# The causal mask of the row-maximum scores carried in 32 spare rows of the contraction

**Profiler page.** The page is one execution under the profiler, slowest core; times in us unless marked ns, Lnnn a source line. Parts: engine busy times, 40 slices in busy tenths (PEclk is TensorE's granted clock), DMA queues, the critical chain, the costliest instruction groups (busy, mean ns, idle before and its releaser), DMA issues. The chain is left out here.

```text
span 1402.7 us, 19910 instructions
## 1 busy us (share of the span) xinstructions
PE 1236.8 (88%) x6983; PEld 884.9 (63%) x6983; DVE 832.4 (59%) x1637; ACT 635.3 (45%) x1173; POOL 302.7 (22%) x329
## 2 busy tenths in 40 slices
PE   5489999999898686379999899998999999899997
PEld 4355555555353565256666487876887787787886
DVE  5577777777684566612222446467767847746544
ACT  2236556565566343123333234465454645636433
POOL 3313233232222122022221104014011402301100
PEclk9789999999999899579999999999999999999999
DMA  4231312312342042754444645235534412232241
GB/s 167 84 87 44 112 30 69 86 44 84 116 147 90 23 161 110 288 193 149 149 149 134 205 153 172 103 107 188 171 121 151 136 72 97 83 116 70 88 143 38
DMA packets 89553, 165.88 MB, mean 118 GB/s; under 512 B 10672, under 2 KB 51152, under 8 KB 87152
## 3 DMA queue, kind: packets, MB, share of 16 engines
q1 hardware_dynamic: 83136, 143.90, 30.2%
q0 software_dynamic: 6320, 20.71, 5.1%
HBM read 117.13 MB, written 47.19 MB: 117 GB/s over the span
## 5 line engine op out<-in xcount | busy, mean ns | idle before, releaser
L436 DVE TENSOR_REDUCE row_max<-ps_banks 128x1 f32<-128x512 f32 (+3 forms) x352 | 214.5, 637 | 74.2 <-PE ps_banks L588 72.2
L315 ACT ACTIVATE weightsT<-ps_banks 128x512 f32<-128x512 f32 (+1 forms) x352 | 183.0, 563 | 122.2 <-PE ps_banks L606 120.6
L587 PE MATMUL ps_banks<-k_stack,q_stack 96*128 96x256 bf16 (+3 forms) x512 | 141.5, 311 | 17.9 <-DMA k_stack<-k_stack 17.1
L606 PE MATMUL ps_banks<-q_stack,k_stack 98*128 98x256 bf16 (+3 forms) x512 | 128.9, 303 | 12.2 <-DMA q_stack<-maxT 8.8
L244 POOL TENSOR_SCALAR_AFFINE_SELECT weightsT<-weightsT 128x512 f32<-128x512 f32 x128 | 80.0, 638 | 232.5 <-ACT weightsT L315 232.5
L78 PE MATMUL ps_gate<-xc,gate_up_h 128*128 128x512 f32 x240 | 96.7, 403 | 12.4 <-DVE gate_up_l L1533 6.3
L1493 ACT CAST act_h<-act 128x512 fp32r<-128x512 f32 x60 | 37.1, 619 | 150.7 <-DVE act L1649 150.7
L588 PE MATMUL ps_banks<-causal,ident 128*128 128x128 bf16 x512 | 102.0, 225 | 0.0
L1173 PE MATMUL slot_ps_g<-experts,slot_xT 128*128 x376 | 95.3, 397 | 7.4 <-ACT slot_xT L1035 1.3
L78 PE MATMUL ps_up<-xc,gate_up_h 128*128 128x512 f32 x240 | 95.9, 399 | 1.7 <-DVE act L1649 1.7
L616 PE MATMUL ps_banks<-weightsT,v_pad 128*32 128x512 f32 (+3 forms) x1024 | 95.8, 446 | 1.2 <-POOL weightsT L244 1.2
(11 more groups left out here) (249 smaller groups left out, 2616.0 us busy)
## 6 DMA issues: line engine op xcount, KB each, us to landing
slot_y<-slot_y SPq DMA_DIRECT2D x47, 256.0 KB, 2.8
raw_g<-folded_g SPq DMA_DIRECT2D x17, 512.0 KB, 3.2
xc<-xnT SPq DMA_DIRECT2D x8, 1024.0 KB, 9.1
wo_raw<-folded_g SPq DMA_DIRECT2D x16, 512.0 KB, 3.3
experts<-in_experts SPq DMA_DIRECT2D x10, 756.0 KB, 4.2
q_parts<-qkT_parts SPq DMA_DIRECT2D x48, 128.0 KB
q_stack<-q_parts SPq DMA_DIRECT2D x32, 192.0 KB
experts<-in_experts SPq DMA_DIRECT2D x2, 2364.0 KB, 10.7
```

The lines of the kernel that those rows point to most:

```text
L315: nc.scalar.activation(weights(n, j)[:, hs[0]:hs[-1] + 1, 0:w], scoreT_bank(n, r)[:, 0:len(hs) * w].rearrange("p (h n) -> p h n", n=w), AC ...
L436: nc.vector.tensor_reduce(row_max[n % 2][:, at:at + (len(hs) - 1) * TPB + 1:TPB], score_bank(n, k)[:, 0:len(hs) * w].rearrange("p (h n) -> ...
L587: nc.tensor.matmul(out[:, o * w:(o + 1) * w], qs[n % BUF][0:KS, h, i * P:(i + 1) * P], ks[n % BUF][0:KS, 0:w], start=True, stop=False)
L606: last = nc.tensor.matmul(scoreT_bank(n, r)[:, o * w:(o + 1) * w], ks[n % BUF][0:KM, j * P:(j + 1) * P], qs[n % BUF][0:KM, h, j * P:T], st ...
```

**Timings so far.**

- Time, median of 3: 1405.78 us
- The profiled execution: 1404.39 us, span 1402.7 us
- Products of `ps_banks` in attention: 71.6 to about 454 us
- 210 to 270 us, busy of 60 us: TensorE 57.92, VectorE 45.78, ScalarE 35.85, GpSimd 19.76; granted clock 1.00
- Mask products, L588: x512, 102.0 us busy, mean 225 ns
- Scores by query, L587: x512, 141.5 us busy, mean 311 ns
- Scores by key, L606: x512, 128.9 us busy, mean 303 ns
- Row maxima, L436 on VectorE: x352, 214.5 us busy, mean 637 ns
- Exponentials, L315 on ScalarE: x352, 183.0 us busy, mean 563 ns
- Maxima by DMA, L206, issue to landing: min 1.6, median 1.7, max 3.3 us

**Computes.**

```python
qg = q.reshape(b, HKV, G, t, DH)
scores = jnp.einsum('bhgtd,bhkd->bhgtk', qg.astype(jnp.float32), k.astype(jnp.float32)) / math.sqrt(DH)
causal = jnp.tril(jnp.ones((t, t), dtype=bool))
scores = jnp.where(causal[None, None, None], scores, jnp.finfo(jnp.float32).min)
attn = jax.nn.softmax(scores, axis=-1).astype(x.dtype)
ctx = jnp.einsum('bhgtk,bhkd->bhgtd', attn, v)
```

**Modification.** The two stacks get all 128 rows. Rows 96 to 127 hold powers of two, made on the host, whose products add a large negative number above the diagonal and nothing elsewhere. A diagonal block is then one product of 128 rows and 128 columns; the blocks to its left are a product of 96 rows. Since the maxima's rows 96 and 97 overwrite two rows of the mask, two DMAs per head put those back with the head's loads, and a third writes the ones into `k_stack` behind the maxima. The other 30 rows are loaded once for each buffer.

```diff
+def mask_rows():
+    group = P // MASK_ROWS
+    query = np.zeros((MASK_ROWS, P), np.uint32)
+    key = np.zeros((MASK_ROWS, P), np.uint32)
+    power = lambda e: (e + 127) << 7
+    at = [MASK_STEP * (group - 1 - 2 * i) // 2 for i in range(group)]
+    for r in range(MASK_ROWS):
+        key[r, (r + 1) * group:] = power(MASK_FAR) | 0x8000
+        for i in range(group):
+            query[r, r * group + i] = power(at[i])
+            key[r, r * group + i] = power(MASK_OWN - at[i]) | 0x8000
...
-        qs = [sb(f"q_stack{i}", [KM, G, T], BF16) for i in range(BUF)]
-        ks = [sb(f"k_stack{i}", [KM, T], BF16) for i in range(BUF)]
+        qs = [sb(f"q_stack{i}", [P, G, T], BF16) for i in range(BUF)]
+        ks = [sb(f"k_stack{i}", [P, T], BF16) for i in range(BUF)]
...
                 sp.dma_start(ks[b][0:KS, :], dram.k_stack[:, g * DH:(g + 1) * DH, tok]).then_inc(s.qs_in[b], 16)
+                load_mask(b, 0, KM - KS)
+
+            def load_mask(b, lo, hi):
+                sp.dma_start(qs[b][KS + lo:KS + hi, :, :], dram.mask_query[lo:hi, :].unsqueeze(1).to_broadcast([hi - lo, G, T])).then_inc(s.qs_in[b], 16)
+                sp.dma_start(ks[b][KS + lo:KS + hi, :], dram.mask_key[lo:hi, :]).then_inc(s.qs_in[b], 16)
...
                     sp.dma_start(qs[n % BUF][KS + part:KS + part + 1, :, :], maxT[n % 2][part * G * TPB:(part + 1) * G * TPB, :]).then_inc(s.max_in[n % BUF], 16)
+                sp.dma_start(ks[n % BUF][KS:KM, :], dram.ones_rows).then_inc(s.max_in[n % BUF], 16)
...
+            for b in range(BUF):
+                load_mask(b, KM - KS, MASK_ROWS)
             store_parts(0)
...
                 for o, h in enumerate(hs):
-                    nc.tensor.matmul(out[:, o * w:(o + 1) * w], qs[n % BUF][0:KS, h, i * P:(i + 1) * P], ks[n % BUF][0:KS, 0:w], start=True, stop=False)
-                    last = nc.tensor.matmul(out[:, o * w + i * P:(o + 1) * w], m.ident16[:], m.causal[:], start=False, stop=True)
+                    if i:
+                        nc.tensor.matmul(out[:, o * w:o * w + i * P], qs[n % BUF][0:KS, h, i * P:(i + 1) * P], ks[n % BUF][0:KS, 0:i * P], start=True, stop=True)
+                    last = nc.tensor.matmul(out[:, o * w + i * P:(o + 1) * w], qs[n % BUF][:, h, i * P:(i + 1) * P], ks[n % BUF][:, i * P:(i + 1) * P], start=True, stop=True)
```

More of the change, by code:

```diff
@@ L49 @@
 OPENING = NT - len(SIDE_AT)
-CONSTANTS = 14
+CONSTANTS = 8
 LOADS, LOAD = 10, 1512
@@ L56 @@
 EPS = 1e-5
-MASKED = -1.0e30
+MASK_ROWS, MASK_STEP, MASK_OWN, MASK_FAR = 32, 32, -5, 75
 def setup_tables():
@@ L73, in setup_tables @@
     return np.stack([cos, sin], 1)
+def mask_rows():
[9 more added lines that the diff above has]
+            key[r, r * group + i] = power(MASK_OWN - at[i]) | 0x8000
+    rows = np.concatenate([np.tile(query, (1, TPB)), np.tile(key, (1, TPB)), np.full((2, T), power(0), np.uint32)])
+    return (rows[:, 0::2] | rows[:, 1::2] << 16).astype(np.uint32).view(np.float32)
 def split_product(nc, out, wh, wl, xh, xl, first=True, last=True):
@@ L248, in _ @@
             nc.gpsimd.memset(m.ident16[:], 0.0).then_inc(s.const, 1)
-            nc.gpsimd.memset(m.causal[:], 0.0).then_inc(s.const, 1)
             nc.gpsimd.memset(m.eps[:], EPS).then_inc(s.const, 1)
-            pool.wait_ge(s.const, 4)
+            pool.wait_ge(s.const, 3)
             for tile in (m.ident, m.ident16):
@@ L254, in _ @@
                                         pattern=[[-1, P]], channel_multiplier=1).then_inc(s.const, 1)
-            nc.gpsimd.affine_select(out=m.causal[:], in_=m.causal[:], compare_op=ALU.is_ge, fill=MASKED, base=0,
-                                    pattern=[[-1, P]], channel_multiplier=1).then_inc(s.const, 1)
             nc.gpsimd.memset(m.v_pad[:], 0.0).then_inc(s.const, 1)
-            pool.wait_ge(s.const, 8)
+            pool.wait_ge(s.const, 6)
             nc.gpsimd.memset(m.v_pad[:, :, :, DH:DH + 1], 1.0).then_inc(s.const, 1)
[L260 to L263, removed]
             nc.gpsimd.memset(m.router_raw[:], 0.0).then_inc(s.const, 1)
@@ L324, in max_copy @@
                 if n >= 2:
-                    a.wait_ge(s.max_in[(n - 2) % BUF], 32 * ((n - 2) // BUF + 1))
+                    a.wait_ge(s.max_in[(n - 2) % BUF], 48 * ((n - 2) // BUF + 1))
                 nc.scalar.copy(maxT[n % 2][:], bank("max", n).bitcast(BF16)[0:2 * G * TPB, 0:P]).then_inc(s.maxT_ready, 1)
             nc.scalar.preload_act_table(ACT.Sqrt)
-            a.wait_ge(s.const, 4)
+            a.wait_ge(s.const, 3)
             deviation(0, TPB)
@@ L336, in _ @@
             xn_high(1)
-            a.wait_ge(s.const, 9)
+            a.wait_ge(s.const, 7)
             for t in range(OPENING):
@@ L579, in scores @@
                 if k == 0:
-                    pe.wait_ge(s.qs_in[n % BUF], 64 * (n // BUF + 1))
+                    pe.wait_ge(s.qs_in[n % BUF], 96 * (n // BUF + 1) + 32)
                 if n * RA + k >= 3:
@@ L599, in scoresT @@
                 if r == 0:
-                    pe.wait_ge(s.max_in[n % BUF], 32 * (n // BUF + 1))
+                    pe.wait_ge(s.max_in[n % BUF], 48 * (n // BUF + 1))
                 if n * RB + r >= 2:
@@ L625, in turn_context @@
                 last.then_inc(s.ctxT_done, 1)
-            pe.wait_ge(s.const, 7)
+            pe.wait_ge(s.const, 5)
             turn_norm(0)
@@ L1870, in __init__ @@
         self.ident, self.ident16 = sb("ident", [P, P]), sb("ident16", [P, P], BF16)
-        self.causal = sb("causal", [P, P], BF16)
         self.eps = sb("eps", [P, 1])
@@ L1878, in __init__ @@
     def __init__(self, nc, ins, out):
+        self.mask_query, self.mask_key, self.ones_rows = (ins["mask_rows"].bitcast(BF16)[lo:hi, :] for lo, hi in ((0, MASK_ROWS), (MASK_ROWS, 2 * MASK_ROWS), (2 * MASK_ROWS, 2 * MASK_ROWS + 2)))
         self.x, self.rope, self.mask, self.b2 = ins["x"], ins["rope"], ins["mask"], ins["b2"]
@@ L1924, in lay_out @@
         "wqT": tr(f("L0_attn_Wq")), "wkT": tr(f("L0_attn_Wk")), "wvT": tr(f("L0_attn_Wv")), "woT": tr(f("L0_attn_Wo")),
-        "rope": setup_tables(),
+        "rope": setup_tables(), "mask_rows": mask_rows(),
         "routerT": tr(f("L0_ffn_gate_w")),
```

**Forecast.** The prediction took TensorE to bound attention: 27 us saved in the main loop, a quarter lost to bank waits, leaves 20 us; added DMAs cost 5 us. 1405.8 - 20 + 5 = 1391 us, range 1379 to 1402.

**Effect.** Faster: a run takes 0.63% less time than it did.

The changed kernel took 1399.33 us (median of 20 runs, 1393.48 to 1404.07), the kernel before 1407.2 us (median of 20 runs, 1402.86 to 1413.37). The medians are 7.9 us apart; the ratio is 0.9937, 95% interval 0.9924 to 0.9951, or 0.63% faster. The profiled executions, from which all times inside the kernel are read, have spans of 1391.7 us after and 1402.7 us before. One execution of 2454.34 us, of the kernel before with half of its exponentials, was in a slower state and is left out of all that follows.

A forecast was written before the change was run, and what follows sets the result against it.

The forecast's parts named there:

- TensorE sets the pace in attention: Attention, 71.6 to 454 us: TensorE is the limit; 512 diagonal blocks stream 128 columns less, 28 us, 27 us without two heads.
- A quarter of it is lost: Attention's main loop: waits for score banks recycled by ScalarE and VectorE lengthen, taking a quarter off 27 us, leaving 20 us.
- The added DMAs cost 5 us: SyncE's queue: three small DMAs per head, 0.6 us per issue, paid in full only at three existing waits and the opening.
- The 1.2 us ahead of the first scores: Opening of attention: the added DMAs delay the first scores by about 1.2 us, part of the 5 us cost.
- The saving of all 30 heads reaches the end: Main loop of attention: the 480 remaining blocks save 27 us, of which all but a quarter, 20 us, shortens the kernel.
- The strongest way to slower: Every head waits for the late third DMA and TensorE's clock drops: 1.5 us more a head, 1425 us; slower 0.06.

**Why the prediction was right in its direction and range and wrong on the way.**

The prediction was 1391 us, 15 us faster than before, in a range of 1379 to 1402. Measured were 1399.3 us, 7.9 us faster. The main cause of the outcome is the 27 us that TensorE streams less; the main cause of its being only 7.9 us is a chain of stores, loads and maxima on SyncE's queue that takes some 20 us whatever TensorE does, three times in the kernel, and the lower clock behind TensorE's longer waits for it. With those stores left out of both kernels the change is worth 19.35 us. The measured time lies in the range, 2.7 us from its slow end, but no term of the prediction stood for this chain; that it is in the range is owed to the range's width.

- **TensorE sets the pace in attention, and 512 products of 128 columns less are worth 28 us, 27 us in the main loop. Right.** A product of 128 columns takes 0.05 to 0.06 us from start to start before and after. With the exponentials halved, so that ScalarE is out of the way, a plain head (one without a projection of later tokens) fell from 9.17 to 8.34 us: 0.83 us of the 16 x 0.055 = 0.88 us. That 128 rows in place of 96 cost nothing was taken for granted, and holds: the weight loads have medians of 99 ns and 98 ns. The Trainium skill, "TensorE: Matmul & The Clock Gate", section "LDWEIGHTS (loading the stationary operand)", says that the number of columns and not of rows sets that time; the trace agrees.
- **A quarter of it is lost to waits for banks that ScalarE and VectorE recycle. Right in kind, too small.** The waits for ScalarE grew from 86 to 111, and a plain head kept 0.42 of 0.88 us; a pair of heads with a projection kept 1.18 of 1.76 us. That it is ScalarE in the plain heads is shown by halving the exponentials: 0.83 in place of 0.42 us. In the pairs the same run kept 1.50 us, so 0.26 us of each pair stays unexplained. With the late stores left out of both kernels, the end of attention moved from 443.6 to 427.5 us: 16.1 of 27 us kept, so 40% is lost there, with what the added DMAs cost, and not 25%.
- **The added DMAs cost 5 us, paid where TensorE already waits for that queue. Right within what was measured, with its parts off.** The kernel before with the added DMAs alone took 1409.7 us against 1406.8 us: 2.9 us, with an interval from 0.6 us less to 4.9 us more than nothing. In its profiled execution attention took 4.7 us longer from the first head's load to its end, 3.7 us of it around the stores, where TensorE's waits for the maxima's DMA had been. An issue took 0.27 to 0.45 us, not 0.6; behind the first wait, of 2.06 us, the clock was granted at 0.50 for 2.45 us, which the prediction had not priced there. The 1.2 us ahead of the first scores did not show in the changed kernel: they start at 71.0 us, against 71.6 us before. The changed kernel without the three DMAs of each head was 9.2 us faster than the kernel before, where the whole change is 7.9 us faster; those two do not differ clearly.
- **The saving of all 30 heads reaches the end, but for that quarter. This step failed.** The three waits for the maxima's DMA were read as the places where three DMAs more would be paid. They are the end of a chain: fifteen stores of the next batch's queries and keys, their landing, the loads that need them, and only then the maxima, all in order on one queue. It took 20.14, 19.97 and 19.51 us before and 20.28, 20.20 and 20.30 us after. What TensorE saves in the heads beside it only lengthens its wait: the three waits, 8.8 us in all, became 15.0 us. They were 11.1 us with the added DMAs alone and 10.8 us with the new products alone. The chains are not equal to the tenth: the three together took 59.6 us before, 60.8 us after, 60.6 us with the DMAs alone and 58.0 us with the products alone. With these differences taken off the waits, the products make 3.6 us and the DMAs 1.4 us of the 5.0 us that remain.

  The longer wait brought a second cost. After 1.26 us of waiting the granted clock had stayed at 1.00; after 3.24 us it was 0.56 and then 0.78, which took an estimated 1.7 us more, and behind the second group (3.14 us of waiting) it averaged 0.71 over the next 11.9 us, or 3.5 us. The longer waits (6.2 us) and the clock (5.2 us) come to 11.4 us.

  Together the three stretches of three heads around the stores grew by 5.2 us, where without the stores they shrink by 4.7 us: 9.9 us. The times show it too: with the late stores left out of both kernels (the later heads loading the first batch again) the change is worth 1395.47 - 1376.12 = 19.35 us in place of 7.9 us. Of these 11.5 us more, 8.9 us lie in attention by the profiled executions (16.1 against 7.2 us at its end); the other 2.6 us are not placed: behind attention the two programs are the same, and single executions differ there by more than that (944.9 to 952.7 us in four kernels). How much of the 11.5 us is the wait and how much the clock was not tested by a run; the split above is read from the traces.
- **The strongest way to slower was that every head waits for the third DMA.** It did not happen: the heads away from the stores show no such wait, and a plain head takes 8.92 us with the three DMAs of each head or without them.

Open stays what TensorE waits for in the 0.26 us of a pair of heads with a projection, and whether stores issued earlier, on another queue or behind the maxima would bring the 11.5 us; none of these was tried.

**What to carry to other kernels.**

A wait that ends a chain on another queue has a fixed end: time saved ahead of it on the busy engine is not reduced but lost, so before a saving is summed over all iterations, subtract those that run beside such a chain, and measure the chain from its first issue to the product it releases. Where TensorE waits 1 us at such a place in the profile, a faster one will wait longer, and a longer wait can cost the clock as well: here a gain of 2 us ahead of a wait cost 1.7 to 3.5 us behind it. A saving by instruction should be checked against the banks it frees: here ScalarE, busy for only 35.85 of 60 us in the middle of attention, took half of it in the plain heads.

**What the runs showed of the hardware.**

TensorE's granted clock stayed at 1.00 (2.4 GHz) after waits of 1.26 and 1.10 us for the DMA and fell to 0.56 and 0.79 in the first 2.4 and 2.7 us after waits of 3.24 and 3.14 us, so two of the three waits cost nothing extra before and 1.7 and 3.5 us after. Behind the third, the longest, the clock was low in both kernels: 0.52 over 4.4 us after a wait of 6.43 us before, 0.50 over 4.4 us after one of 8.65 us in the changed kernel. In between, the length of the wait alone did not settle it: of two waits of 2.06 us, one (the added DMAs alone) was followed by 0.50 over 2.45 us and the other (the new products without the DMAs of each head) by 1.00 over 12 us. Nor did it settle how long the clock stayed low: behind waits of 3.34 and 8.81 us in the changed kernel with half of the exponentials it averaged 0.58 over 12 us, behind those of 3.14 and 8.65 us in the changed kernel 0.72 and 0.80. The Trainium skill, "TensorE: Matmul & The Clock Gate", section "What's actually happening", describes the two levels and that idleness brings the lower one; the trace agrees with the levels: the same product of 512 columns is 0.39 and 0.63 us long. A small DMA of two rows on SyncE's queue took 0.27 us to issue with one row of 1 KB on each of two partitions and 0.45 us with four, and 0.43 us for the ones, two rows of 1 KB again; each of the two that write the maxima's rows took 0.6 us.
